# Turning one tile's gathered rows on VectorE in 32x32 blocks, broadcasting ids by DMA, and a third layer on VectorE

**Profiler page.** One profiled execution on the slowest core, in us unless ns is written; L12 is line 12 of the kernel. 1 busy time (PEld: TensorE's weight loads), 2 busy tenths in 40 slices (PEclk: granted clock), 3 DMA queues, 4 the chain that ended last, 5 costly groups with the idle time before them and its releaser, 6 DMA issues.

```text
span 137.6 us, 3433 instructions
## 1 busy us (share of the span) xinstructions
PE 107.6 (78%) x1498; PEld 85.1 (62%) x1498; DVE 65.4 (47%) x148; ACT 49.3 (36%) x76; POOL 67.4 (49%) x70
## 2 busy tenths in 40 slices
PE   4999999999999999998311111169499899899594
PEld 3777777787777778886210100048399798698392
DVE  1699779999998999930000000002314214211520
ACT  3770734968557755440200000012204112611221
POOL 4777888878887888787777777200000000000000
PEclk9999999999999999999855555556999999999999
DMA  4999999921121112121122112100000000000000
GB/s 113 348 402 386 397 388 357 187 82 46 32 57 38 38 41 62 38 57 44 51 57 57 45 50 57 38 5 5 5 5 0 5 5 5 0 5 5 0 5 1
DMA packets 5355, 12.11 MB, mean 88 GB/s; under 512 B 1808, under 2 KB 2320, under 8 KB 5340
## 3 DMA queue, kind: packets, MB, share of 16 engines
q1 hardware_dynamic: 3276, 7.89, 16.4%
q0 software_dynamic: 1920, 3.94, 10.4%
q10 hardware_dynamic: 144, 0.06, 0.2%
HBM read 11.88 MB, written 0.00 MB: 86 GB/s over the span
## 4 chain that ended last, share of the span: by engine, by line
PE 75%; issue 18%; ACT 2%; DVE 2%; DMA 1%; DVEq 0%
PE dots_ps L347 37%; PE dots_ps L382 11%; PE emb_ps L368 5%; PE layer_v_ps L417 3%; PE layer_s_ps L417 3%; PE layer_v_ps L430 3%; PE layer_s_ps L430 3%; PE layer_v_ps L324 2%; PE dots_ps L417 2%; PE layer_s_ps L324 2%; PE emb_ps L316 2%; PE emb_ps L397 2%; DMA ids_row<-in_ids_oh 1%; ACT fold L509 1%; PE layer_v_ps L437 1%
## 5 line engine op out<-in xcount | busy, mean ns | idle before, releaser
L307 POOL DMA_INDIRECT rows<-in_tbl,ids_sb x60 | 65.8, 1096 | 19.1 <-issue 17.8
L581 DVE TENSOR_SCALAR onehot<-ids_rel 125x512 fp32r<-125x512 f32 x100 | 39.2, 442 | 4.4 <-ACT ids_rel L488 1.6
L347 PE MATMUL dots_ps<-onehot,table_hi 125*128 125x512 f32 x100 | 40.1, 423 | 0.0
L347 PE MATMUL dots_ps<-onehot,table_lo 125*128 125x512 f32 x100 | 38.3, 405 | 0.0
L382 PE MATMUL dots_ps<-emb_t 128*27 128x27 f32 x1024 | 15.4, 200 | 20.4 <-issue 20.4
L382 PEld LDWEIGHTS dots_ps<-emb_t 128*27 128x27 f32 x1024 | 12.5, 112 | 22.8 <-issue 21.5
L347 PEld LDWEIGHTS dots_ps<-onehot,table_hi 125*128 125x128 f32 x100 | 19.7, 199 | 6.5 <-issue 2.6
L592 DVE STREAM_TRANSPOSE dots_t<-dots_ps 128x416 f32<-128x416 f32 x8 | 4.5, 595 | 40.3 <-PE dots_ps L382 40.3
L493 ACT COPY emb_t<-dots_ps 128x512 f32<-128x512 f32 x12 | 13.5, 1127 | 25.2 <-PE dots_ps L347 25.2
L347 PEld LDWEIGHTS dots_ps<-onehot,table_lo 125*128 125x128 f32 x100 | 19.8, 198 | 4.1
L500 ACT COPY emb_t<-emb_ps 128x512 f32<-128x512 f32 (+1 forms) x16 | 10.5, 653 | 29.1 <-PE emb_ps L368 29.0
(11 more groups left out here) (41 smaller groups left out, 65.6 us busy)
## 6 DMA issues: line engine op xcount, KB each, us to landing
table<-in_tbl SPq DMA_DIRECT2D x9, 512.0 KB
table<-in_tbl SPq DMA_DIRECT2D x2, 640.0 KB
w_sb<-in_w SPq DMA_DIRECT2D x2, 512.0 KB
rows<-in_tbl,ids_sb POOLq DMA_INDIRECT x60
table<-in_tbl SPq DMA_DIRECT2D x2, 256.0 KB, 3.2
w_sb<-in_w SPq DMA_DIRECT2D x1, 222.0 KB
ids_sb<-in_ids_pt ACTq DMA_DIRECT2D x1, 54.0 KB, 1.9
feat_t<-in_dense_t SPq DMA_DIRECT2D x1, 32.0 KB
```

Source lines behind the costliest of these rows:

```text
L307: nc.gpsimd.indirect_dma_start(rows[:, t % ROW_TILES, slot, :], None, tables[SLOT_FEATURE[slot]], bass.IndirectOffsetOnAxis(ap=ids_sb[:, a ...
L347: mm = nc.tensor.matmul(bank, rows_c, onehot[0:TP, (BASE[o] + c) % ONEHOT_CHUNKS, :], start=(n == 0), stop=(n == len(steps) - 1))
L581: nc.vector.tensor_single_scalar(onehot[0:TP, n % ONEHOT_CHUNKS, :], ids_rel[0:TP, o % 2, :], float(c), op=ALU.is_equal).then_inc(onehot_m ...
```

**Starting point.**

| what | value |
|---|---|
| median of 3 runs | 140.1 us (139.79 to 143.28) |
| profiled execution, its span | 139.36 us, 137.6 us |
| PE busy | 107.6 us (78%) |
| DVE, ACT busy | 65.4 us (47%), 49.3 us (36%) |
| POOL busy | 67.4 us (49%) |
| ids spread over partitions by TensorE | L324, 12 matmuls |
| third layer, L437, all four tiles | x16, 2.6 us PE busy |

**Task.**

```python
e = jnp.stack([tbl_0[ids[:, 0]], ..., tbl_26[ids[:, 26]]], axis=1)   # 512 x 27 x 128
z = jnp.einsum('bfd,bgd->bfg', e, e)[:, TRIL_I, TRIL_J]              # 512 x 351
h = jnp.concatenate([z, dense_ctx], axis=1)
h = jnp.maximum(h @ W_top1 + b_top1, 0.0)
h = jnp.maximum(h @ W_top2 + b_top2, 0.0)
y = h @ W_top3
```

**Modification.** Nine of the twelve tables' ids no longer go through TensorE: a DMA writes each id row of 2 KB to all 128 partitions. The raw-table buffer shrinks from ten tables to seven. Two groups of the second tile's turns move from the lookups to behind them. The third tile's gathered rows are turned by VectorE, 16 block transposes a group, straight from `rows` into `emb_t`. For three tiles layer two is computed with samples on the partitions, and VectorE does the bias, the ReLU and the product with `w3` with a running sum; one small matmul turns the three columns of results. The last tile keeps the old form of the layers. The list of steps changes accordingly.

```diff
-RAW = 10
+RAW = 7
-WARM_START = [2, 5]
+WARM_START = [2, 1]
-BESIDE_LOOKUP = {3: "turn.0.0", 4: "turn.0.1", 5: "turn.0.2", 6: "turn.0.3", 7: "turn.1.0", 8: "turn.1.1",
-                 9: "turn.1.2", 10: "turn.1.3"}
+BESIDE_LOOKUP = {4: "turn.0.0 turn.0.1", 6: "turn.0.2 turn.0.3", 9: "turn.1.0 turn.1.1"}
 AFTER_LOOKUPS = """
-dots.0.0 turn.2.0 dots.0.1 turn.2.1 dots.0.2 dots.0.3 spread.0
-dots.1.0 lower.0 upper.0 turn.2.2 dots.1.1 fold.0 layer1.0 dots.1.2 more1.0 relu1.0 dots.1.3 spread.1
-layer2.0 turn.2.3 lower.1 upper.1 more2.0 dots.2.0 fold.1 layer3.0 layer1.1 dots.2.1 more1.1 relu1.1 dots.2.2 layer2.1
-dots.2.3 spread.2 more2.1 turn.3.0 lower.2 upper.2 turn.3.1 layer3.1 turn.3.2 fold.2 turn.3.3 layer1.2
-dots.3.0 more1.2 relu1.2 dots.3.1 layer2.2 dots.3.2 more2.2 dots.3.3 spread.3 layer3.2 lower.3 upper.3
+dots.0.0 turn.1.2 dots.0.1 turn.1.3 dots.0.2 dots.0.3 spread.0 blocks.2.0
+dots.1.0 dots.1.1 lower.0 upper.0 fold.0 layer1.0 dots.1.2 more1.0 relu1.0 dots.1.3 spread.1
+layer2.0 more2.0 lower.1 upper.1 fold.1 blocks.2.1 blocks.2.2 layer1.1 more1.1 relu1.1 blocks.2.3 layer2.1 more2.1 dots.2.0 dots.2.1
+dots.2.2 dots.2.3 spread.2 turn.3.0 turn.3.1 lower.2 upper.2 fold.2 layer1.2 turn.3.2 more1.2 relu1.2
+layer2.2 turn.3.3 more2.2 dots.3.0 dots.3.1 dots.3.2 dots.3.3 spread.3 sums.2 warm.6 lower.3 upper.3
 fold.3 layer1.3 more1.3 relu1.3 layer2.3 more2.3 layer3.3
 """
...
+        def load_ids(sp, o):
+
+            if o >= SPREAD + IDS_RING:
+                sp.wait_ge(ids_shifted, o - IDS_RING + 1)
+            sp.dma_start(ids_all[:, (o - SPREAD) % IDS_RING, :],
+                         ids_oh[o * B:(o + 1) * B].partition_broadcast(P)).then_inc(ids_all_in[o - SPREAD], 16)
...
+                    if t == BLOCKS_TILE:
+                        pe.wait_ge(blocks_turned, GROUPS)
...
+                for k in ks[half * M1 // 2:(half + 1) * M1 // 2]:
+                    mm = nc.tensor.matmul(h2_ps(t), h1[:, k, :], w2_sb[:, k, :],
+                                          start=(k == ks[0]), stop=(k == ks[-1]))
...
+            def turn_blocks(t, g):
+
+                slots = slice(group_slots(g).start, group_slots(g).stop)
+                dve.wait_ge(rows_in[t][g], 16 * len(group_slots(g)))
+                for j in range(4):
+                    for c in range(4):
+                        last = nc.vector.transpose(
+                            emb_t[32 * c:32 * c + 32, t, :, j, slots].rearrange("d i s -> d s i"),
+                            rows[32 * j:32 * j + 32, t % ROW_TILES, slots, 32 * c:32 * c + 32])
+                last.then_inc(blocks_turned, 1)
...
             def layer2(t):
-                dve.wait_ge(h2_summed, t * M2 + 1)
-                nc.vector.tensor_scalar(h2[:, 0, :], layer_ps[0][:, 0:P], b2_sb[:, 0:1], 0.0,
+
+                dve.wait_ge(h2_summed, t + 1)
+                nc.vector.tensor_tensor(h2[:, :], h2_ps(t), b2_sb[:, :], ALU.add).then_inc(h2_biased, 1)
+                dve.wait_ge(h2_biased, t + 1)
+                nc.vector.scalar_tensor_tensor(h2_w3[:, :], h2[:, :], 0.0, w3_sb[:, :], ALU.max, ALU.mult,
+                                               accum_out=y_by_p[:, t:t + 1]).then_inc(y_done, 1)
...
```

More of the change, by code:

```diff
@@ L33 @@
 SPLIT = 3
-RAW = 10
+RAW = 7
 RAW_CHUNKS = BASE[RAW]
 RAW_AT = [BASE[o] % RAW_CHUNKS for o in range(NO)]
-WARM_START = [2, 5]
+WARM_START = [2, 1]
+SPREAD = 3
+IDS_RING = 5
+BLOCKS_TILE = 2
 ROW_TILES = 3
@@ L98, in fold_order, with dlrm_tower @@
     return order
-def dlrm_tower(nc, ids_pt, ids_oh, tables, tables_oh, dense_t, w1, b1, w2, b2, w3, out):
+def dlrm_tower(nc, ids_pt, ids_oh, tables, tables_oh, dense_t, w1, b1, w2, b2, w3, b2_by_p, w3_by_p, out):
     N1, N2 = w1.shape[1], w2.shape[1]
@@ L121, in dlrm_tower @@
         first_row = sb("first_row", [P, 2])
-        select = sb("select", [NO, NO], F32R)
+        select = sb("select", [SPREAD, SPREAD], F32R)
         ids_sb = sb("ids_sb", [P, TILES * NF], I32)
-        ids_row = sb("ids_row", [NO, B], I32)
-        ids_flat = sb("ids_flat", [NO, B], F32R)
+        ids_row = sb("ids_row", [SPREAD, B], I32)
+        ids_flat = sb("ids_flat", [SPREAD, B], F32R)
+        ids_all = sb("ids_all", [P, IDS_RING, B], I32)
         ids_rel = sb("ids_rel", [P, 2, B])
@@ L137, in dlrm_tower @@
         w2_sb = sb("w2_sb", [P, M1, N2])
-        w3_sb = sb("w3_sb", [P, M2])
+        w3_sb = sb("w3_sb", [P, N2])
+        w3_col = sb("w3_col", [P, M2])
+        b2_col = sb("b2_col", [P, M2])
         b1_sb = sb("b1_sb", [P, M1])
-        b2_sb = sb("b2_sb", [P, M2])
+        b2_sb = sb("b2_sb", [P, N2])
         h1 = sb("h1", [P, M1, P])
-        h2 = sb("h2", [P, M2, P])
-        y_sb = sb("y_sb", [1, B])
+        h2 = sb("h2", [P, N2])
+        h2_w3 = sb("h2_w3", [P, N2])
+        h2_last = sb("h2_last", [P, M2, P])
+        y_by_p = sb("y_by_p", [P, TILES - 1])
+        y_sb = sb("y_sb", [TILES - 1, P])
+        y_last = sb("y_last", [1, P])
         emb_ps = ps("emb_ps", [P, 2, 512])
@@ L150, in dlrm_tower @@
         layer_ps = [ps("layer_v_ps", [P, 512]), ps("layer_s_ps", [P, 512])]
-        y_ps = layer_ps[0][0:1, 0:P]
         ids_in = sem("ids_in")
@@ L157, in dlrm_tower @@
         table_in = [[sem(f"table{o}_{part}_in") for part in range(len(load_parts(o)))] for o in range(NO)]
+        ids_all_in = [sem(f"ids_all{o}_in") for o in range(SPREAD, NO)]
         ids_shifted = sem("ids_shifted")
@@ L171, in dlrm_tower @@
         turn_copied = sem("turn_copied")
+        blocks_turned = sem("blocks_turned")
         dots_filled = sem("dots_filled")
@@ L181, in dlrm_tower @@
         h2_summed = sem("h2_summed")
+        h2_biased = sem("h2_biased")
+        y_done = sem("y_done")
+        y_turned = sem("y_turned")
+        y_copied = sem("y_copied")
         h2_done_v = sem("h2_done_v")
@@ L184, in dlrm_tower @@
         y_summed = sem("y_summed")
-        y_copied = sem("y_copied")
+        y_last_copied = sem("y_last_copied")
         y_out = sem("y_out")
@@ L248, in ids_ps, with h2_ps @@
             return layer_ps[o % 2]
+        def h2_ps(t):
+            return layer_ps[1][:, 2 * P:2 * P + N2]
+        y_ps = layer_ps[0][0:TILES - 1, 2 * P:3 * P]
+        y_last_ps = layer_ps[0][0:1, 0:P]
         block = ctx.enter_context(nc.Block())
@@ L263, in load_weights @@
             sp.dma_start(feat_t[ZL:KL, KT - 1, :], dense_t).then_inc(weights_in, 16)
-            sp.dma_start(w3_sb[:, :], w3).then_inc(weights_in, 16)
+            sp.dma_start(w3_sb[:, :], w3.partition_broadcast(P)).then_inc(weights_in, 16)
+            sp.dma_start(w3_col[:, :], w3_by_p).then_inc(weights_in, 16)
+            sp.dma_start(b2_col[:, :], b2_by_p).then_inc(weights_in, 16)
             sp.dma_start(b1_sb[:, :], b1).then_inc(weights_in, 16)
-            sp.dma_start(b2_sb[:, :], b2).then_inc(weights_in, 16)
+            sp.dma_start(b2_sb[:, :], b2.partition_broadcast(P)).then_inc(weights_in, 16)
         @block.sync
         def _(sp):
-            sp.dma_start(ids_row[:, :], ids_oh).then_inc(ids_row_in, 16)
+            sp.dma_start(ids_row[:, :],
+                         ids_oh[0:SPREAD * B].rearrange("(o b) -> o b", b=B)).then_inc(ids_row_in, 16)
             for o in range(NO):
+                if o >= SPREAD:
+                    load_ids(sp, o)
                 if o >= RAW:
@@ L276, in _ @@
             load_weights(sp)
-            sp.wait_ge(y_copied, TILES)
-            sp.dma_start(out.rearrange("b o -> o b"), y_sb[:, :]).then_inc(y_out, 16)
-            sp.wait_ge(y_out, 16)
+            sp.wait_ge(y_copied, 1)
+            sp.dma_start(out[0:(TILES - 1) * P, :].rearrange("(t p) o -> t (p o)", p=P),
+                         y_sb[:, :]).then_inc(y_out, 16)
+            sp.wait_ge(y_last_copied, 1)
+            sp.dma_start(out[(TILES - 1) * P:TILES * P, :].rearrange("p o -> o p"),
+                         y_last[:, :]).then_inc(y_out, 16)
+            sp.wait_ge(y_out, 32)
         @block.gpsimd
@@ L315, in warm_up @@
                 for _ in range(count):
-                    nc.tensor.matmul(emb_ps[:, 1, 0:P], ident[:, :], ident[:, :], start=True, stop=True)
+                    nc.tensor.matmul(dots_ps[:, 0, 0:P], ident[:, :], ident[:, :], start=True, stop=True)
             def spread_ids(o):
@@ L323, in spread_ids @@
                     pe.wait_ge(ids_shifted, o - 1)
-                nc.tensor.matmul(ids_ps(o)[0:TP, :], select[:, o:o + 1].broadcast_to((NO, TP)), ids_flat[:, :],
+                nc.tensor.matmul(ids_ps(o)[0:TP, :], select[:, o:o + 1].broadcast_to((SPREAD, TP)), ids_flat[:, :],
                                  start=True, stop=True).then_inc(ids_spread, 1)
@@ L375, in dots_fill @@
                     pe.wait_ge(lookup_copied, NO)
-                    wait_copied(emb_use["turn", t, GROUPS - 1])
+                    if t == BLOCKS_TILE:
+                        pe.wait_ge(blocks_turned, GROUPS)
+                    else:
+                        wait_copied(emb_use["turn", t, GROUPS - 1])
```

(113 more changed lines are left out.)

**Outcome.** Slower: a run takes 21.8% more time than it did.

The changed kernel took 171.94 us (median of 10 runs, 170.11 to 173.85), the kernel before 140.51 us beside it: a ratio of 1.218, 95% interval 1.212 to 1.224. The profiled execution took 172.38 us with a span of 170.6 us. It is 22% slower, far outside the range. Some executions of a kernel take longer than the rest (beside the first four experiments six of seven of the kernel before took 154.6 to 158.0 us and one 140.61, beside the last one of seven took 159.19), so the ratio is between the fast ones and the experiments are compared with 140.5 us.

The account below looks back on a forecast made before the run. Bounds: lookups to about 66 us, then work after TensorE's restart near 89 us, when gathers end. Savings against transpose waits and dots fills put last dots near 133 us; an unchanged 10 us tail follows: 144 us, 136 to 149.

Parts of the forecast that it names:

- the range: Whole kernel: 136 to 149 us around the predicted 144 us.
- The direction and the mechanism: Behind the gathers: 5 to 6 us worse, chance 0.56 for slower, block transposes on VectorE making TensorE wait.
- the price of one transpose: Third tile on VectorE: about 0.19 us for 128 elements, from 595 ns for 416, so 3 us a group.
- The wait at the ReLU: Second tile: blocks 2.1 and 2.2, some 6 us, ahead of its ReLU; TensorE waits about 4 us.
- The first fold: Behind the starved stretch: lands near 98.5 us as before, though the first transpose group stands ahead of upper.0.
- the sum: Work behind TensorE's restart: savings and added waits put the last dots near 133 us instead of 127.5.
- The unbroken dots fills: Late dots fills run without a break: with blocks 2.3 they add 1 to 2 us.
- the earlier end of the lookups: Lookups may end 5 or 6 us earlier, but TensorE restarts at about 89 us, so the gain is lost.
- The strongest way to the other side: Starved stretch is shorter or of fixed length; 5 us stay gained, 135 us or less; chance 0.27 for faster.

Follow-up runs that it names:

- the first four experiments: Changed kernel, third tile's turns on TensorE: 147.76 us; transposes moved ahead: 154.79; kernel before with 45 gathers: 150.62; TensorE's turns plus 64 unused transposes: 152.49.
- the last one: Changed kernel with the third tile turned by TensorE and the old list of steps: 142.79 us, kernel before 140.49 us beside it.

**Why the prediction was wrong.**

**The main cause of the outcome.** VectorE's block transposes of the third tile make most of the loss: with only these undone the kernel took 147.8 us instead of 171.9, 24 of the 31 us. Most of that is where they stand. VectorE follows the list in order, and 16 of them stood ahead of the first tile's fold and 32 ahead of the second tile's ReLU, while TensorE had little else to do. The chain of waits has VectorE's block transposes for 10.8% of 170.6 us, 18.4 us. With the same 64 moved ahead into VectorE's idle stretch the kernel took 154.8 us, 17 us less than the change. The time from the second tile's fold to the third's shows it best: 10.9 us before, 29.3 us in the changed kernel and 17.3 us with the 64 moved ahead. This interval, which holds the wait for the ReLU, makes 18.4 of the 33 us by which the last fold came later; it also took over dots fills that the kernel before did earlier.

**The direction and the mechanism were right.** The prediction said slower, with the first fold and the second tile's ReLU held back by the transposes in front of them. Both waits are there: TensorE waited 4.7 us for the first fold and 9.3 us for the ReLU.

**The step that failed: the price of one transpose.** It took 0.19 us for 128 elements, from 595 ns for 416 elements of the existing one, as if the time were in proportion. The trace has 0.40 us, 24.7 us of VectorE in all against some 12. Measured alone, a single 32x32 block takes 202 ns and four side by side 302 ns, so about 169 ns are a fixed cost and 1.04 ns come with each element; by these two numbers 416 elements are about 600 ns, close to the 595 ns that were scaled down. Writing with a stride of 108 elements adds 100 ns. The Trainium skill, VectorE: DVE Perf Modes, section "The TRN2 errata", states for a copy a measured fixed term of about 150 cycles, which at its 0.96 GHz is an estimate of 156 ns; for the transposes the trace comes near it, with 169. The Trainium skill, SBUF — State Buffer, section Specifications (TRN2), says that each crossing to a new 16-byte line pays a penalty; that fits the 100 ns of the strided writes, though no run here tried a stride between 1 and 108 elements.

**What followed from it.** The wait at the ReLU was put at 4 us and was 9.3. With 0.41 us from one transpose to the next, the same sum gives 6.6 us for the first group instead of 3 and 13.3 us for the next two instead of 6: about 11 us more, and a forecast near 155 (an estimate from these numbers). So the price alone accounts for 11 of the 28 us that the forecast of 144 us lacked.

**The first fold was too early even at the predicted price.** It was put at 98.5 us, no later than before, and came at 105.0. The prediction let TensorE run again at about 89 us, "as before"; the trace of the kernel before has it running freely only from 91.75 us, and the changed kernel from 92.52. The first 16 transposes could start at 97.96 us, so with 3 us for them the fold would have come near 101.5 us. The other 3.5 us are their price.

**The term that was missing: TensorE's clock.** With TensorE nearly idle the granted clock was 0.50 of full speed, 1.2 GHz, from 60 to 90 us, and 0.52 from 100 to 110 us, around the wait for the first fold. Behind the wait for the ReLU eight matmuls of layer two took 3.57 us, where the first tile's had taken 1.97, and where the second tile's took 1.97 as well with the transposes moved ahead or undone. So this wait was paid for twice, and the sum charged it once at full clock. From 140 to 150 us the granted clock was 0.50; the kernel before had 1.00 from 100 us to its end. Behind the first fold twelve matmuls of layer one took 2.90 us where they had taken 1.57, but this one can't be laid to the transposes alone: they took 2.90 us too with the third tile turned by TensorE and the old list of steps, where TensorE waited for no transpose. How much of the loss the clock makes in all, no run separates.

**The unbroken dots fills were under-priced.** A fill is a quarter of a tile's dot products. The sum had 1 to 2 us for them and the last group of transposes together. With the turns back on TensorE the kernel was still 7.3 us over the kernel before, and with the old list of steps as well it took 142.8 us: 5 us for the list as a whole, by the medians. The old list put dots fills between the halves of a layer, where TensorE waits for a ReLU. The new one runs up to four fills in a row, and among them the changed kernel's chain has three gaps, of 2.10, 1.93 and 2.19 us, in which nothing but issue holds TensorE: 6.2 us. With only the turns back there are two, of 0.81 and 1.87 us, and with the old list none above 0.51 us from 100 us on. What makes these gaps wasn't tested.

**That the earlier end of the lookups is lost was right.** They ended 8.4 us earlier, not 5 or 6 (the last lookup's copy began at 56.6 us, and at 65.0 before), and TensorE ran freely again at 92.5 instead of 91.8 us. In all seven traces it does so 4.5 to 5.0 us after the last gather, whatever stands before; with 45 instead of 60 gathers it did at 66.8 us, 5.0 us after the last one. The strongest way to the other side, a starved stretch with a length of its own, is thereby ruled out. Why issue is slow beside the gathers, and what sets its beginning (25 us in that one run, 57 to 67 in the others), stays open.

**What moving the transposes ahead doesn't give back.** With them in the idle stretch the kernel took 7 us more than with TensorE's turns. That stretch is not free: with 64 transposes there that have no consumer, beside TensorE's turns, the one run took 152.5 us instead of 147.8, and TensorE got 21 matmuls between 59 and 90.5 us. With VectorE idle it got 35 or 36 in three kernels. That both engines draw on one slow supply of instructions is what the traces suggest; it wasn't shown by a run that separates it, nor how much of the 7 us it makes.

**What to carry to other kernels.**

Price a small VectorE instruction by a fixed part and a part for each element, from two rows of different size, and never by scaling down a large one; 64 small pieces carry the fixed part 64 times. Work given to an engine that follows a list in order is free only if nothing that another engine waits for stands behind it, and a wait that it makes for TensorE can be paid again in matmuls at half clock. A saving ahead of a stretch whose end something else sets (here the last gather) is worth nothing, and an idle engine inside that stretch may not be free either: compare the other engines' instructions there with and without the new work.

**What the runs showed of the hardware that was not expected.**

- While GpSimd's indirect DMAs run, first TensorE and then VectorE can fall to an instruction every 0.7 to 2.8 us with no semaphore to wait for, and both recover 4.5 to 5.0 us after the last gather ends.
- A VectorE transpose of 32x128 lasts 302 ns written side by side and 404 ns with a stride of 108 elements. In a row of 16, those that cross partition quarters follow each other every 417 ns, those within a quarter every 276 ns.
- On one chip six of seven executions of the kernel before took 154.6 to 158.0 us instead of 140.6. No trace of these exists here; the one execution with a starved stretch that begins at 25 us suggests that they had it too.
